# Graph attention on one core: the finished accumulator is copied out of PSUM by ScalarE instead of VectorE

## What was changed

The copy of the finished accumulator, with its two waits, goes from VectorE's program to ScalarE's. VectorE had it after its multiply of step 3; ScalarE has it after its second exponential of step 3. For the last chunk it stands at the end of ScalarE's program. The transposes wait for the same semaphore as before.

```diff
         @block.scalar
+            def take(c, par, wd):
+                act.wait_ge(pv_done, (c + 1) * NT + CREDIT)
+                act.wait_ge(tq_ready, c + 1)
+                act.activation(accs[:, 0:wd], acc[:, par, 0:wd], ACT.Copy).then_inc(acc_out, 1)
...
                     act.wait_ge(clip_a, n + 1)
                     act.activation(wa[:, r, :, 0:wd], wa[:, r, :, 0:wd], ACT.Exp).then_inc(exp_a, 1)
-            all_chunks(act, chunk, lambda c, par, wd: None)
+                    if after and t == LAG:
+                        take(c - 1, 1 - par, CW)
+            all_chunks(act, chunk, take)
...
         @block.vector
-            def take(c, par, wd):
-                dve.wait_ge(pv_done, (c + 1) * NT + CREDIT)
-                dve.wait_ge(tq_ready, c + 1)
-                dve.tensor_copy(accs[:, 0:wd], acc[:, par, 0:wd]).then_inc(acc_out, 1)
...
                     weights(c, par, t, wd)
-                    if after and t == LAG:
-                        take(c - 1, 1 - par, CW)
...
             def end(c, par, wd):
-                take(c, par, wd)
                 divide(c, par, wd // 4)
```

## What the kernel has to compute

```python
q = (embeds[rows] @ qW).reshape(e, HEADS, dh)      # HEADS = 4, dh = 24
k = (embeds[cols] @ kW).reshape(e, HEADS, dh)
v = (embeds[cols] @ vW).reshape(e, HEADS, dh)
scores = jnp.clip(jnp.einsum('ehd,ehd->eh', q, k), -10.0, 10.0)
exp_s = jnp.exp(scores)
norms = jax.ops.segment_sum(exp_s, rows, num_segments=nvar)[rows]
w = exp_s / (norms + 1e-08)
res = jax.ops.segment_sum(w[:, :, None] * v, rows, num_segments=nvar).reshape(nvar, d)
return embeds + res
```

## Baseline

| | before |
|---|---|
| median of 3 runs | 3002.05 us (3001.08 to 3005.8) |
| the profiled execution: its time, its span | 3000.49 us, 2998.7 us |
| busy share of the span: VectorE, ScalarE, GpSimd, TensorE | 91%, 75%, 54%, 74% |
| VectorE in a step: cut of `scb` (L1362), clip (L1367), multiply to `wb` (L1336), mean | 668, 1151, 1162 ns |
| ScalarE in a step: cut of `scb` (L1291), exponential of `scb` (L1295), of `wa` (L1299), mean | 557, 959, 1008 ns |
| copy of the accumulator (L1344) | 13 times, median 651 ns |
| idle time of ScalarE ahead of L1295, ahead of L1291, in all | 152.9 us, 148.2 us |

### Profiler output for the unedited kernel

How to read it: one execution, slowest core, us unless ns; L and a number is a source line. 1 busy time by engine, 2 the same in 40 slices (tenths; PEclk the granted TensorE clock), 3 DMA queues, 4 the chain that set the end, 5 groups by cost and what they waited for, 6 DMA issues and landing times. The chain is left out here.

```text
span 2998.7 us, 73314 instructions
## 1 busy us (share of the span) xinstructions
PE 2221.8 (74%) x23141; PEld 1052.9 (35%) x23141; DVE 2725.4 (91%) x3788; ACT 2255.9 (75%) x3445; POOL 1608.4 (54%) x941
## 2 busy tenths in 40 slices
PE   4599999999999866666666666666666666666666
PEld 3477777777777611111111111111111111111111
DVE  7788888888888689999999999999999999999998
ACT  2376666666666578888888888888788888888887
POOL 3311111111111157777777777777777777777776
PEclk9999999999999989999999999999999999999999
DMA  6588888888888633333333333333333323333332
GB/s 197 165 298 287 287 287 286 287 287 287 286 287 287 229 94 86 86 88 88 87 86 87 89 88 86 87 89 87 86 87 89 88 83 89 86 87 89 86 88 54
DMA packets 318188, 449.81 MB, mean 150 GB/s; under 512 B 118239, under 2 KB 279591, under 8 KB 317953
## 3 DMA queue, kind: packets, MB, share of 16 engines
q1 hardware_dynamic: 251364, 278.54, 33.7%
q10 hardware_dynamic: 65789, 166.79, 14.1%
q0 software_dynamic: 800, 1.64, 0.2%
HBM read 268.78 MB, written 178.07 MB: 149 GB/s over the span
## 5 line engine op out<-in xcount | busy, mean ns | idle before, releaser
L1319 POOL TENSOR_TENSOR wa<-wa,counts 128x968 f32<-128x968 f32 (+1 forms) x637 | 1424.8, 2237 | 497.0 <-ACT wa L1299 497.0
L1233 PE MATMUL sca<-qb,kb 32*128 32x484 f32 (+1 forms) x2548 | 695.0, 622 | 614.6 <-DVE wa L1367 596.5
L1336 DVE SCALAR_TENSOR_TENSOR wb<-scb,counts 128x968 f32<-128x968 f32 (+1 forms) x637 | 740.5, 1162 | 55.0 <-issue 4.0
L1367 DVE TENSOR_SCALAR wa<-sca 128x968 f32<-128x968 f32 (+1 forms) x637 | 733.3, 1151 | 0.0
L1295 ACT ACTIVATE scb<-scb 128x968 f32<-128x968 f32 (+1 forms) x637 | 611.1, 959 | 152.9 <-DVE scb L1362 152.8
L1233 PE MATMUL scb<-qb,kb 32*128 32x484 f32 (+1 forms) x2548 | 695.0, 622 | 0.0
L1299 ACT ACTIVATE wa<-wa 128x968 f32<-128x968 f32 (+1 forms) x637 | 642.1, 1008 | 25.9
L1246 PE MATMUL acc<-wb,vb 128*32 128x484 f32 (+1 forms) x2548 | 645.8, 586 | 2.5 <-POOL wa L1319 2.5
L1246 PE MATMUL acc<-wa,vb 128*32 128x484 f32 (+1 forms) x2548 | 645.8, 585 | 0.0
L1233 PEld LDWEIGHTS sca<-qb,kb 32*128 32x128 f32 x2548 | 192.6, 184 | 1161.3 <-DVE wa L1367 1127.4
L977 ACT ACTIVATE slab<-grp 128x392 f16<-128x392 f32 x784 | 378.6, 497 | 268.3 <-PE grp L1081 262.1
(11 more groups left out here) (159 smaller groups left out, 2010.0 us busy)
## 6 DMA issues: line engine op xcount, KB each, us to landing
count_d<-rowsT ACTq DMA_DIRECT2D x294, 512.0 KB, 3.6
counts<-count_d SPq DMA_DIRECT2D x588, 242.0 KB, 2.6
attr_w<-in_edge_attr SPq DMA_DIRECT2D x392, 240.0 KB, 3.7
counts<-count_d SPq DMA_DIRECT2D x49, 232.0 KB, 2.5
keys_d<-srct SPq DMA_DIRECT2D x1, 3437.5 KB
keys_d<-srct ACTq DMA_DIRECT2D x1, 3437.5 KB
dst_w<-dstf_d SPq DMA_DIRECT2D x196, 5.0 KB, 4.1
count_d<-rowsT ACTq DMA_DIRECT2D x49, 64.0 KB, 1.6
```

The source lines that it names most:

```text
L1233: last = pe.matmul(bank, kb[32 * q:32 * q + 32, t * P:(t + 1) * P], qb[32 * q:32 * q + 32, par, 0:wd], start=True, stop=True)
L1319: pool.tensor_tensor(wa[:, r, :, 0:wd], wa[:, r, :, 0:wd], cnt[:, t % C, 0:wd].unsqueeze(1).to_broadcast([P, 2, wd]), ALU.mult).then_inc(w ...
L1336: dve.scalar_tensor_tensor(out=wb[:, ring(t), :, 0:wd], in0=scb[:, (par + t) % 2, :, 0:wd], scalar=REST_LO, in1=cnt[:, t % C, 0:wd].unsque ...
L1367: dve.tensor_scalar(wa[:, r, :, 0:wd], sca[:, :, 0:wd], CLIP, -CLIP, ALU.min, ALU.max).then_inc(clip_a, 1)
```

## On the chip

Change in run time: -0.14%.

The changed kernel took 2998.03 us (median; 2995.74 to 3001.02), the kernel before 3001.70 us in the same comparison (2999.71 to 3005.8). The ratio is 0.9986, 95% interval 0.9980 to 0.9993: about 4 us faster. The profiled execution has a span of 2994.1 us, against 2998.7 us.

The account below looks back on a forecast made before the run. The prediction took VectorE to set the attention's pace, 2.98 us between cuts. Twelve chunks at 0.25 us each gave 3 us gained, so 2999.0 us, range 2995.5 to 3003.0 us.

Parts of the forecast that it names:

- VectorE sets the pace; its copy of 0.65 us costs 0.48 us, so at most 5.8 us can be had: VectorE, step 3 of twelve chunks: three operations fill 2.98 us; the copy adds 0.48 us, at most 5.8 us to regain.
- The thirteenth copy, at the end, stays on the path and gains some 0.1 us: Last chunk, after the loop: the copy still holds up the end on ScalarE, gaining some 0.1 us.
- On ScalarE the copy delays its next cut, and of the 0.48 us only 0.25 us comes back: ScalarE, step 4: behind a copy of about 0.56 us, 0.15 us returns at once, another 0.1 us next step.
- The copy might need another function table, at 2.6 us a chunk: ScalarE's copy, each chunk: two table loads of 1.28 us, net 28 us, giving 3030 us; held unlikely, slower 0.05.
- 3 us in all: Whole kernel: twelve chunks gaining 0.25 us each give 3 us, 0.1% of the time.

## Looking back

### Why the prediction was right in its time, and where its steps were not

The main cause of the 4 us gained: the copy cost VectorE 0.48 us in each of twelve chunks, and on ScalarE it cost nothing. The step that holds the copy went from 3.46 us to the 2.98 us of every other step, 12 x 0.48 = 5.8 us, and with a copy put back on VectorE while ScalarE kept its own, a step 0.48 us longer came back in all twelve chunks and the kernel took 3005.37 us, with 3002.58 us for the kernel before. About 2.6 us of the 5.8 us were lost elsewhere, at instructions that started late because both engines' programs had changed length. The times: 2998.03 us after, 3001.70 us before.

- **"VectorE sets the pace; its copy of 0.65 us costs 0.48 us, so at most 5.8 us can be had."** The price was right: of the 0.65 us, 0.09 us fell into a time in which VectorE would still have waited for the scores, and 0.08 us overlapped with the cut behind it; the distance between two cuts, 3.46 less 2.98 us, gave the 0.48 us exactly. That VectorE's three operations fill the step was not quite so. In an ordinary step its next cut starts with ScalarE's, when the scores arrive, which TensorE forms once VectorE's clip is done, and VectorE has some 0.08 us to spare: a multiply that started 0.28 us late moved the next cut by 0.20 us.
- **"The thirteenth copy, at the end, stays on the path and gains some 0.1 us."** Right: from the start of that copy to the first transpose it took 0.69 us on VectorE and 0.61 us on ScalarE. The rest of the 0.95 us gained behind the last cut is mostly TensorE's: its last four transposes took 1.11 us in the kernel before and 0.65 us in the changed one.
- **"On ScalarE the copy delays its next cut, and of the 0.48 us only 0.25 us comes back."** This step failed: all 0.48 us came back. The prediction strung the recorded lengths together, 0.56 us for the copy and 0.56 us for the cut with gaps between them, and put the end of the cut near 1.20 us after the recorded end of the exponential ahead of the copy. In the trace the copy starts 0.09 us before that end, the cut follows the copy's start after 0.45 us, and the cut is over 0.93 us after that end. The exponential starts 0.03 us behind the cut, where the prediction had put 0.08 us. In all it starts 0.32 us sooner than foreseen, at its usual 0.76 us behind VectorE's cut. With two copies in a row on ScalarE the step took 3.36 us for 2.98 us, so the room was used up by the first; a copy as long as the prediction priced it would not have been free. The Trainium skill, "ScalarE: Activation LUTs", section "What ACT_TABLE_LOAD costs", says that ACTIVATEs (ScalarE's instructions) run back to back overlap by about 93 ns; this trace agrees with its 0.09 and 0.11 us.
- **"The copy might need another function table, at 2.6 us a chunk."** It did not: one table load of 1.28 us at this line in both kernels. The Trainium skill, "ScalarE: Activation LUTs", section "Table sets: the hidden batching unit", counts copy and relu among the functions that stand in every set; the single load agrees with that.
- **A term that the prediction did not have: the length of the programs.** Moving the copy and its waits made the loop's program four instructions shorter on VectorE and four longer on ScalarE. ScalarE's exponential of scb started about 0.28 us late, and VectorE's multiply 0.34 to 0.37 us late, wherever they stood at places a multiple of 128 instructions apart; cuts, clips and the other exponential at such places started no later than elsewhere. After the change, two such places fell on the exponential and the multiply in every second chunk of the loop, and steps 29 and 46 went from 2.98 to 3.18 and 3.25 us. With two empty instructions more ahead of the attention on each engine, and the copy left on ScalarE, these steps were 2.98 us again and the kernel took 2995.83 us (0.9977 of the kernel before, 0.9968 to 0.9987). With two more on VectorE alone and the copy left there, ten such late steps appeared in the loop of the kernel before, three more outside it, and it took 3007.02 us (1.0012, 1.0003 to 1.0021).
- **"3 us in all."** Near the measurement by luck, because two misses nearly cancel: 12 x (0.48 - 0.25) = 2.8 us more were gained at the copy than foreseen, and 2.6 us were lost to late starts that were not foreseen.

### What to carry to other kernels

Price an operation by the distance between two equal points of the loop with and without it, on the engine that it leaves and on the one that it goes to; recorded lengths overstated it on both, 0.65 us for 0.48 us and 0.56 us for 0.45 us. An engine with idle time in every step can take work for nothing only as far as its own handoff to the slower engine is not late: here one copy fitted and a second one cost 0.38 us. When a kernel with a tight loop changes by a few tenths of a per cent, look for single late steps at fixed places before naming a cause: here two empty instructions on VectorE cost the kernel before 4.4 us (3.6 us of late steps in its trace), and the move itself won 3.7 us.

### What the runs showed of the hardware that was not expected

- **Late starts at fixed places of the program.** VectorE's multiply starts 0.34 to 0.37 us late and ScalarE's exponential of scb about 0.28 us late at places 128, 256 or 384 instructions apart, in every pass of the loop. Shifting the programs by two instructions moved the late steps to the places worked out ahead of the run, in both kernels. The Trainium skill, "Runtime: NRT & Kernel Launch", section "Instruction fetch mechanics", says that an engine's instruction memory is refilled in blocks of 256 instructions and that crossing a block is mostly hidden. A refill could make such a pattern, but in this case the places are 128 apart (824 and 952 on ScalarE, 1608 and 1736 on VectorE), and these two instructions are late at every one of them that they hold. Other instructions there show no delay: a clip at place 1224 starts 0.58 us after its cut, an exponential of wa at place 952 1.77 us after it, as in other steps. In the first chunk, ahead of the loop, the places are one lower in the same pattern (695 for ScalarE, 967 for VectorE). That an instruction fetch is what the engines wait for was not shown.
- **TensorE's clock falls behind the division, in some chunks, and at the turn of the loop.** The windows of the kernel before in chunk 1, around and behind step 7, with busy time and count of PE, PEld, DVE, ACT and POOL, then the granted clock, the share of DMA and GB/s; the first stretch is ahead of that step:

```profile
1227.00:1233.00 6.00, 4.14 (x36) 0.99 (x40) 5.84 (x7) 5.11 (x7) 4.54 (x3) 1.00 0.32 85
...
1233.00:1239.00 6.00, 4.09 (x32) 0.79 (x29) 5.75 (x9) 4.17 (x6) 3.57 (x3) 0.90 0.31 83
...
1239.00:1245.00 6.00, 4.95 (x36) 1.14 (x32) 5.15 (x6) 4.62 (x6) 3.83 (x3) 0.82 0.29 68
```

The same stretches of the changed kernel in the same chunk:

```profile
1226.00:1232.00 6.00, 4.11 (x36) 0.97 (x36) 5.80 (x6) 5.11 (x7) 4.54 (x3) 1.00 0.30 83
1232.00:1238.00 6.00, 4.06 (x32) 0.91 (x32) 5.75 (x9) 4.18 (x6) 3.55 (x3) 1.00 0.32 83
1238.00:1244.00 6.00, 4.09 (x32) 0.94 (x32) 5.84 (x7) 5.10 (x7) 4.54 (x3) 1.00 0.27 60
```

In the kernel before, TensorE had idled for 1.91 us at the division, and a pair of its matmuls then took 1.02 us for 0.60 us; the granted clock of 0.90 and 0.82 means the lower of its two levels, 1.2 GHz for 2.4 GHz, for part of each of the two stretches. In the changed kernel it had idled for 1.90 us at the same place and kept the higher level, so this idle time alone does not decide. In the kernel before, steps 8 to 10 lost about 0.7 us by the lower level. This happened behind 5 of 12 divisions in the kernel before, 2 in the changed kernel and none in the changed kernel with shifted programs; in the other three runs, whose step 3 or 4 was long, behind 4 or 5. The same happens where the loop turns: in the changed kernel TensorE had idled for 2.08 us ahead of chunk 5, its granted clock was 0.50 in step 0, and that step took 3.88 us for 2.98 us; steps 0 or 1 of chunks 3, 5, 7 and 9, the first of their passes, were long in this way, in the kernel before those of chunk 9 alone. Whether the copy's delay on VectorE has a part in either was not isolated. In the profiled executions the two cancel, 2.0 us won at steps 8 to 10 and 2.0 us lost at steps 0 and 1; whether they also cancel in the median times was not shown, as each kernel has one profile.
